# Opening of an eight-core attention and feed-forward kernel: the first sequence transposed on TensorE, ScalarE normalising, probabilities and stores regrouped

**Profile.** The page is one execution under the profiler, slowest core; times in us unless marked ns, Lnnn a source line. Parts: engine busy times, 40 slices in busy tenths (PEclk is TensorE's granted clock), DMA queues, the critical chain, the costliest instruction groups (busy, mean ns, idle before and its releaser), DMA issues.

```text
span 5830.1 us, 80833 instructions; the slowest of 8 cores (5822.2 to 5830.1 us)
## 1 busy us (share of the span) xinstructions
PE 5683.7 (97%) x30592; PEld 2864.6 (49%) x30592; DVE 1446.7 (25%) x3073; ACT 925.3 (16%) x2112; POOL 1304.6 (22%) x708
## 2 busy tenths in 40 slices
PE   3999999999999999999999999999999999999999
PEld 1566666666664444444444444444444444444444
DVE  4366655555553111111111111111111111111111
ACT  1233333333334000000110000000010000000000
POOL 0111111101112222222222222222222222222222
PEclk9999999999999999999999999999999999999999
DMA  9433424212235444755544475554446555444554
GB/s 247 142 131 130 140 84 113 80 65 84 70 89 178 147 159 143 217 187 204 181 151 155 146 213 191 203 177 156 151 151 208 195 200 179 159 146 156 177 197 148
DMA packets 290363, 911.30 MB, mean 156 GB/s; under 512 B 149696, under 2 KB 149696, under 8 KB 202944
## 3 DMA queue, kind: packets, MB, share of 16 engines
q1 hardware_dynamic: 257728, 839.00, 43.8%
q10 hardware_dynamic: 32256, 67.12, 3.1%
HBM read 805.39 MB, written 67.11 MB: 150 GB/s over the span
## 4 chain that ended last, share of the span: by engine, by line
PE 90%; DVE 4%; issue 3%; ACT 1%; DMA 1%; SPq 1%; DVEq 0%; ACTq 0%; POOL 0%; POOLq 0%
PE pu L434 42%; PE pu L449 21%; PE pu L362 11%; PE pu L462 8%; PE pu L374 5%; PE pt L399 2%; ACT arena L650 1%; PE pav L414 1%; PE ps L388 1%; DVE mx L527 1%; SPq L267 1%; DVE nms L531 1%; DVE arena L541 1%; DMA stage<-x 1%; DMA arena<-xn_h 0%
## 5 line engine op out<-in xcount | busy, mean ns | idle before, releaser
L434 PE MATMUL pu<-arena,ring 128*128 128x512 bf16 x11264 | 2437.0, 379 | 0.0
L346 POOL CAST ring<-stage 128x2048 bf16<-128x2048 f32 (+1 forms) x672 | 1245.1, 1853 | 4074.5 <-PE pu L434 1758.3
L434 PEld LDWEIGHTS pu<-arena,ring 128*128 128x128 bf16 x11264 | 1101.3, 98 | 1323.3 <-issue 0.2
L449 PE MATMUL pu<-arena,ring 128*128 128x512 bf16 x5632 | 1236.5, 379 | 0.0
L362 PE MATMUL pu<-arena,ring 128*128 128x512 bf16 x4096 | 931.4, 381 | 109.4 <-DMA arena<-xn_h 109.4
L449 PEld LDWEIGHTS pu<-arena,ring 128*128 128x128 bf16 x5632 | 551.1, 98 | 664.5
L569 DVE SCALAR_TENSOR_TENSOR arena<-pu,us_sb,arena 128x512 bf16<-128x512 f32 x352 | 264.3, 751 | 2078.5 <-PE pu L434 2067.9
L362 PEld LDWEIGHTS pu<-arena,ring 128*128 128x128 bf16 x4096 | 401.8, 98 | 565.3 <-issue 117.3
L669 ACT ACTIVATE arena<-pu,gs_sb 128x512 f32<-128x512 f32 x352 | 241.9, 687 | 2089.3 <-PE pu L434 2089.1
L374 PE MATMUL pu<-arena 128*128 128x256 bf16 x4096 | 489.0, 273 | 0.0
L462 PE MATMUL pu<-arena,ring 128*128 128x512 bf16 x2048 | 462.9, 379 | 0.0
(11 more groups left out here) (25 smaller groups left out, 1231.4 us busy)
## 6 DMA issues: line engine op xcount, KB each, us to landing
stage<-gu SPq DMA_DIRECT2D x352, 1024.0 KB, 6.0
stage<-dw SPq DMA_DIRECT2D x128, 1024.0 KB, 6.2
stage<-wqk SPq DMA_DIRECT2D x64, 1024.0 KB, 7.5
stage<-wo SPq DMA_DIRECT2D x64, 1024.0 KB, 7.1
stage<-dw SPq DMA_DIRECT2D x64, 768.0 KB, 6.0
stage<-x SPq DMA_DIRECT2D x32, 1024.0 KB, 8.8
stage<-wv SPq DMA_DIRECT2D x32, 1024.0 KB, 4.9
arena<-xtr SPq DMA_DIRECT2D x128, 256.0 KB, 7.5
```

The source lines that it names most:

```text
L346: gp.tensor_copy(ring[:, r % R, 0:cols], stage[:, slot, 0:cols]).then_inc(wcast, 1)
L434: mm = te.matmul(pu[2 * (u % 2) + which][:], wsl[:, 128 * hc:128 * (hc + 1)], bf(XNW[tc] + 512 * hc, 512), start=(hc == 0), stop=(hc == 15))
L449: mm = te.matmul(pu[2 * (u % 2)][:], ring[:, r_dn(w, hb, ic // 16) % R, 128 * (ic % 16):128 * (ic % 16 + 1)], bf(hdn(ic) + 512 * tc, 512), ...
```

**Old kernel.**

- median of 3 runs: 5830.73 us (5830.58 to 6000.77)
- profiled execution: own time, span: 5831.89 us, 5830.1 us
- granted TensorE clock, mean of each core: 0.998 to 0.999
- TensorE matmul busy: 5683.7 us (97%)
- VectorE busy: 1446.7 us (25%)
- GpSimd busy: 1304.6 us (22%)
- ScalarE busy: 925.3 us (16%)
- HBM read, written: 805.39 MB, 67.11 MB

**Task.**

```python
xn = layernorm(x)                                  # over 2048 features, x is [16, 2048, 2048]
q, k, v = xn @ Wq, xn @ Wk, xn @ Wv                # 16 heads of 128
scores = q @ k.T * 128**-0.5 + block_mask          # 64-token blocks, |bi - bj| <= 2
s = (softmax(scores) @ v) @ Wo
g = silu((silu(xn @ gate_w.T * gate_s) * (xn @ up_w.T * up_s)) @ down_w.T * down_s)
out = x + s * g
```

**Modification.** For the first sequence, ScalarE applies the normalisation (scale and bias per token), TensorE transposes each tile against the identity into the banks of `ps`, and VectorE moves the result into `XN`; a plain DMA stores the chunks for later reading as `xt_h`. The first six tiles have places of their own in memory not yet in use, and are loaded around the first weights. In the attention steps the exponentials are written into one of two `ATT` buffers and normalised in place, the transposed ones go to one of two `ATTT` buffers, outputs are stored every second step in place of every fourth, and the statistics of the second sequence stand between the row maximum and the normalising. Pair 7 runs chunk by chunk, so that each chunk of the second sequence can be loaded as its place falls free.

```diff
-EXP = 32768
-ATT = 33536
-OST = (34304, 35328)
+ATT = (32768, 33536)
+OST = (34304, 34816)
+ATTT = (35328, 36096)
-ATTT = 82176
+
+X0 = (4096, 12288, 20480, 28672, 73984, 78080)
...
-    return q % 8 == 0 or q == 15
+    return q % 8 == 0 or q % 8 == 7
...
-    o = [("x", t) for t in range(4)]
-    o += [("r", r_qk(0, 0)), ("r", r_qk(0, 1)), ("v", 0, 0), ("v", 0, 1), ("r", r_qk(0, 2)), ("r", r_qk(0, 3))]
-    o += [("x", t) for t in range(4, 16)]
+    o = [("r", r_qk(0, 0)), ("v", 0, 0), ("v", 0, 1), ("r", r_qk(0, 1)), ("r", r_qk(0, 2)), ("r", r_qk(0, 3))]
+    o += [("x", t) for t in range(6, 16)]
     for q in range(1, 16):
-        o += [("v", q, 0), ("v", q, 1)]
+        tiles = [("x", t) for t in range(16 + 4 * (q - 3), 20 + 4 * (q - 3))] if 3 <= q <= 6 else []
+        o += tiles[:1] + [("v", q, 0), ("v", q, 1)]
         for i in range(4):
-            if 3 <= q <= 6:
-                o.append(("x", 16 + 4 * (q - 3) + i))
-            o.append(("r", r_qk(q, i)))
+            o += [("r", r_qk(q, i))] + tiles[i + 1:i + 2]
     o += [("r", r) for r in range(64, 64 + 152 * NW)]
...
-    xn_h = dram("xn_h", [8, 512, DM], BF16, "Internal")
+    xn_h = dram("xn_h", [4, 512, DM], BF16, "Internal")
+    xt_h = dram("xt_h", [4, 128, 8192], BF16, "Internal")
...
-                    if prev[0] == "x":
+                    if prev[0] == "x" and prev[1] < 16:
                         sp.wait_ge(xn_done, prev[1] + 1)
+                    elif prev[0] == "x":
+                        sp.wait_ge(xn2_done, prev[1] - 15)
                     else:
...
+            def store_chunk(c):
+
+                sp.wait_ge(x_ev, 8 * (c + 1))
+                sp.dma_start(out=xt_h[c], in_=bf(XN[c], 8192)).then_inc(xt_st[c], 16)
+
             def transpose_chunk(cg):
                 for k in range(4):
-                    sp.wait_ge(xn_st[k], 16 * (cg + 1))
+                    sp.wait_ge(xn_st[k], 16 * (cg - 3))
                 if cg >= 5:
-                    sp.wait_ge(u_b, 128)
+                    sp.wait_ge(u_b, 112 + 4 * (cg - 4))
+                    sp.wait_ge(xt_st[cg - 5], 16)
                 sp.dma_start(out=bf(XN[cg % 5], 8192).rearrange("p (c t) -> p c t", t=512),
...
             def load_xnw(w):
                 for tc in range(2):
                     else:
                         sp.wait_ge(u_b, (128, 244)[tc])
-                    sp.dma_start(out=bf(XNW[tc], 8192).rearrange("p (c t) -> p c t", t=512),
-                                 in_=xn_h[2 * w + tc], transpose=True).then_inc(xnw_in[tc], 16)
+                    if w < 2:
+                        for c in range(4):
+                            sp.wait_ge(xt_st[c], 16)
+                        sp.dma_start(out=bf(XNW[tc], 8192), in_=xt_h[2 * w + tc]).then_inc(xnw_in[tc], 16)
+                    else:
+                        sp.dma_start(out=bf(XNW[tc], 8192).rearrange("p (c t) -> p c t", t=512),
+                                     in_=xn_h[2 * w + tc - 4], transpose=True).then_inc(xnw_in[tc], 16)
...
+            for t in range(4):
+                load_x0(t)
+                if t == 0:
+                    sp.dma_start(out=ident_sb[:], in_=ident).then_inc(id_in, 16)
             for n, item in enumerate(LOADS):
                 load_piece(n, item)
-                if item in (("x", 7), ("x", 11), ("x", 15)):
-                    transpose_chunk(item[1] // 4 - 1)
-                if item == ("v", 1, 1):
-                    transpose_chunk(3)
+                if item == ("r", r_qk(0, 1)):
+                    load_x0(4)
+                if item == ("r", r_qk(0, 2)):
+                    load_x0(5)
+                if item == ("x", 15):
+                    sp.dma_start(out=gs_sb[:], in_=gs).then_inc(c_in, 16)
+                    sp.dma_start(out=us_sb[:], in_=us).then_inc(c_in, 16)
+                    sp.dma_start(out=ds_sb[:], in_=ds).then_inc(c_in, 16)
+                for c in range(4):
+                    if item == ("r", r_qk(1 + c // 2, 1 + 2 * (c % 2))):
+                        store_chunk(c)
+                if item == ("r", r_qk(7, 3)):
+                    transpose_chunk(4)
                 if item == ("r", r_qk(8, 0)):
-                    transpose_chunk(4)
-                if item == ("r", r_qk(9, 0)):
                     for cg in range(5, 8):
                         transpose_chunk(cg)
-                    if item == ("r", r_gu(w, 10, 0)):
+                    if item == ("r", r_gu(w, 12, 0)):
...
+                    if q == 1:
+
+                        gp.wait_ge(xn_done, 4)
...
-                    te.wait_ge(xn_in[cg % 5], 16 * (cg // 5 + 1))
+                    if seq == 0:
+                        te.wait_ge(x_ev, 8 * (tc + 1))
+                    else:
+                        te.wait_ge(xn_in[cg % 5], 16)
...
-                for sl in range(2):
-                    for c in range(wd // 128):
-                        mm = te.transpose(pt[:, 384 * sl + 128 * c:384 * sl + 128 * (c + 1)],
-                                          bf(ATT + 384 * sl + 128 * c, 128), ident_sb[:])
+                for c in range(wd // 64):
+                    mm = te.transpose(pt[:, 128 * c:128 * (c + 1)], bf(ATT[a % 2] + 128 * c, 128), ident_sb[:])
...
+            def transpose_x(t):
+                te.wait_ge(xn_done, t + 1)
+                for half in range(2):
+                    if t:
+                        te.wait_ge(x_ev, 2 * t - 1 + half)
+                    for k in range(8):
+                        mm = te.transpose(ps[:, half, :].bitcast(BF16)[:, 128 * k:128 * (k + 1)],
+                                          bf(LNX[t % 2] + 1024 * half + 128 * k, 128), ident_sb[:])
+                    mm.then_inc(x_mm, 1)
+
+            te.wait_ge(id_in, 16)
+            for t in range(4):
+                transpose_x(t)
             for u in range(16):
                 qk_group(u)
                 v_group(u)
+                for t in ((4,), (5,), (6, 7))[u] if u < 3 else (u + 5,) if u < 11 else ():
+                    transpose_x(t)
...
+            def ln_stats(t, quarters):
+
...
+                if t >= 2 and 0 in quarters:
+                    ve.wait_ge(mv_done, t - 1)
+                for c in quarters:
+                    i = ve.bn_stats(bn6[t % 2][:, 6 * c:6 * (c + 1)], tile[:, 512 * c:512 * (c + 1)])
+                    if c == 3:
+                        i.then_inc(bn_done, 1)
+                        ve.wait_ge(bn_done, t + 1)
+                        if 2 <= t < 18:
+                            ve.wait_ge(xn_done, t - 1)
+                        elif t >= 18:
+                            ve.wait_ge(xn2_done, t - 17)
+                        ve.bn_aggr(mv[t % 2][:], bn6[t % 2][:]).then_inc(mv_done, 1)
+                        if t < 16:
+                            ve.wait_ge(mv_done, t + 1)
+                            ve.tensor_scalar(ngm[t % 2][:], mv[t % 2][:, 0:1], -1.0, None,
+                                             op0=ALU.mult).then_inc(ngm_done, 1)
             def ln_apply(t):
                 slot = POS[("x", t)] % NST
                 ve.wait_ge(rs_done, t + 1)
+                if t < 18:
+                    ve.wait_ge(x_mm, 32)
+                else:
+
+                    ve.wait_ge(xn_st[(t - 2) % 4], 16 * ((t - 18) // 4 + 1))
+                ve.tensor_scalar(bf(LNX[t % 2], 2048), stage[:, slot, :], mv[t % 2][:, 0:1], rstd[t % 2][:, 0:1],
+                                 op0=ALU.subtract, op1=ALU.mult).then_inc(xn2_done, 1)
+
+            def move_x(t):
+                for half in range(2):
+                    ve.wait_ge(x_mm, 2 * t + half + 1)
+                    ve.tensor_copy(
+                        bf(XN[t // 4], 8192).rearrange("p (c t) -> p c t", t=512)[:, 8 * half:8 * half + 8, 128 * (t % 4):128 * (t % 4 + 1)],
+                        ps[:, half, :].bitcast(BF16).rearrange("p (c t) -> p c t", t=128)).then_inc(x_ev, 1)
...
-                if a:
-                    ve.wait_ge(t_mm, a)
                 for sl in range(2):
-                    i = ve.tensor_scalar(bf(ATT + 384 * sl, wd), bf(EXP + 384 * sl, wd), inv[:, sl:sl + 1], None,
-                                         op0=ALU.mult)
+                    i = ve.tensor_scalar(bf(ATT[a % 2] + wd * sl, wd), bf(ATT[a % 2] + wd * sl, wd), inv[:, sl:sl + 1],
+                                         None, op0=ALU.mult)
...
-                if a:
-                    ve.wait_ge(av_mm, a)
-                ve.tensor_copy(bf(ATTT, 768).rearrange("p (s k) -> p s k", k=384)[:, :, 0:wd],
-                               pt[:, 0:768].rearrange("p (s k) -> p s k", k=384)[:, :, 0:wd]).then_inc(t_ev, 1)
+                if a >= 2:
...
-                k = (a // 4) % 2
+                k = (a // 2) % 2
                 ve.wait_ge(av_mm, a + 1)
-                if a % 4 == 0 and a >= 8:
-                    ve.wait_ge(ao_st[k], 16 * (a // 8))
```

(169 more changed lines are left out.)

22 lines of the change are left out of this document (7 added, 15 removed).

**Forecast.** TensorE, working in order, was taken to bound nearly the whole kernel. Attention starting 52 us earlier, with attention waits unchanged and pair 7's gain about offset, gave 5830.7 - 52 = 5779 us, range 5765 to 5801.

**Effect.** Run time went down by 0.57%.

| | before | after |
|---|---|---|
| median | 5834.14 us (9 runs) | 5804.75 us (9 runs) |
| ratio after to before | | 0.9943, 95% interval 0.9923 to 0.9963 |
| profiled execution: own time, span | 5831.89, 5830.1 us | 5800.9, 5799.4 us |
| span of the eight cores | 5822.2 to 5830.1 us | 5759.0 to 5799.4 us |
| TensorE matmul busy, slowest core | 5683.7 us | 5728.7 us |

What follows compares the result with a forecast made beforehand.

Steps and rivals of the forecast that it cites:

- The main cause: Opening: without the way through HBM, attention steps begin near 146 us instead of near 198 us, 52 us earlier.
- four groups done near 68 us: Opening: first group starts near 32 us, the next wait for tiles 4 to 7; four groups are done near 68 us.
- The rest: Opening after four groups: twelve groups 62 us, eight tile transposes 11 us at 1.3 us each, some 4 us low clock.
- the clock: Opening after the change: some 4 us lost at the low clock before the attention steps begin near 146 us.
- Nothing in the change touches the attention waits: Attention steps: TensorE's 31.3 us of waits for normalised probabilities, over 62 steps, stay; nothing in the change shortens them.
- Pair 7 and the attention parts: Pair 7 chunk by chunk may give 2 us; doubled stores and statistics ahead of normalising may cost about as much.
- The strongest way to the other side: Attention: late transposes make 256 steps wait some 0.9 us more, costing 230 us, ending near 6009 us; chance of slower 0.03.

**Why the prediction was right, and where it was not.**

The prediction said: TensorE bounds the kernel, the change removes its 109 us of waiting for transposed chunks, attention begins at 146 us in place of 198, nothing else moves, and the time is 5779 us (5765 to 5801). Measured was a ratio of 0.9943 (0.9923 to 0.9963), which on the 5830.7 us of before is 5797.5 us; the median was 5804.75 us. The kernel won 33 us (0.57%). The main cause is the earlier start of attention, 56 to 63 us on the six cores at the full clock; the slowest core kept 27 us of it. That the time still fell inside the range is partly luck: a larger gain in the opening and two losses that the forecast did not have cancel for the most part.

**The main cause is as forecast.** The opening no longer sends the normalised sequence through HBM, and attention begins at 135.7 us in place of 193.7 on core 0, 58 us earlier, and at 136.4 in place of 198.5 us on core 5, from whose rows the forecast was made. With the old opening put back and every other part of the change kept, the gain was gone: ratio 1.0013 (0.9990 to 1.0035). With only the tiles' own places and their load order taken away, attention began at 145.0 to 148.9 us, so these carry 9 to 14 us. Whether the rest is the way through HBM alone or in part the normalising moved to ScalarE was not parted.

**The opening was mis-sized by 10 us.** The prediction had four groups done near 68 us; the fourth ended at about 66. The rest was shorter than its 77 us: a tile transpose among dense matmuls took 0.9 us of TensorE's time (a group with one takes 6.10 us, without one 5.20), where 1.3 us had been worked out, and no low clock of 1.2 GHz came behind the fourth group on this core, where 4 us had been set. Together that makes the start 10 us earlier than the 146 us forecast.

**The step that failed is the clock.** The prediction gave the clock 4 us, for time at 1.2 GHz, and had no term for another level. On cores 6 and 7 the granted clock stood at 0.81 from 49.5 to 209 us, but for 3.4 us. Core 7 had won 40.6 us at the first scores and core 0 58.0, and by step 8 the two stood at 32.5 and 57.3: about 25 us given back by the one core that sets the metric. Cores without it and without the next item took 5757 to 5764 us, below the forecast range.

The Trainium skill's page "TensorE: Matmul & The Clock Gate", Part 1, section "Seeing it yourself", tells of a peak-current limiter that takes a whole die to 13/16 of the clock, 1.95 GHz, once three of its cores run dense matmuls, and holds it while the load lasts. The trace has the same level, 0.81. It differs in two things: here only two of a die's four cores were held (6 and 7, with 4 and 5 at 1.00), and they were let go near 209 us with the load going on. In a longer execution, of 6660 us, two cores of a die stood at 0.81 from 34 us and the other two from 1595 us.

What sets it off stays open. The new opening, with groups and loading interleaved, had cores at a mean clock of 0.990 to 0.995 in 6 of 14 executions over all its variants: 5 of 6 on the chip of the main measurement, none of 3 on a second chip, 1 of 5 on a third. On the first chip the kernel before took 5830.3 to 5834.1 us in five of nine executions, which leaves no room for it, and the other four were over 1% longer; so the record speaks for the new opening making it more frequent there, without showing why. It is not bound to that opening: on the second chip one of 11 executions of the kernel before (5853.6 us) and one of five with the old opening put back (5863.7 us) had four cores at 0.990 to 0.996. With all tile transposes ahead of the groups, so that the groups ran dense from 97 us with loading and normalising over, none of seven executions had a core under 0.998; but that was on the second chip, where the interleaved opening did not have it either. In the three traces that show its onset in the opening it came at 34 to 51 us, before the groups ran without a gap.

**"Nothing in the change touches the attention waits" failed too, by some 10 us on half of the cores.** The 30 us of waits for normalised probabilities stayed (30.1 before, 29.5 after, core 0). But every fourth x tile of the second sequence is now asked for only 4.3 us before VectorE wants its statistics, where the kernel before had 10.7 us or more everywhere, and a tile took 7 to 11 us to land. Two parts of the change did that: the first x tile of four stands ahead of the v pieces in the load order, and the normalising of a tile, which frees its stage slot, comes two attention steps later, its first statistics one step later. On one core of each pair the tile came up to 7 us late for VectorE, which held up the normalising of the probabilities by 5 us, and TensorE's clock fell to 1.2 GHz behind it. Core 1 lost 10 us in this way between steps 8 and 40. With the statistics moved back behind the outputs the wait stood in front of the values, and all cores took 5776.5 to 5796.6 us with none at 0.81, so that place was worth keeping. With the old load order of the tiles the time was 5771 to 5773 us and the ratio 0.9898 (0.9877 to 0.9919), against 5776 to 5801 us and 0.9921 (0.9898 to 0.9943) for the unchanged kernel beside it: the intervals overlap. Its cores were about 5 us faster, but tiles still came up to 6 us late on one core of each pair, and 13 us remained between partners. The time in hand was 4.5 us there, one attention step of 6.2 us less than the 10.7 us of the kernel before with the same order; a kernel with both put back was not run.

**Pair 7 and the attention parts** had been put at 2 us less an equal cost. Between steps 40 and 120 core 0 won 6.7 us (lead 57.3 to 64.0), and the eight cores 4 to 7 us. Which part of the change gives this was not tried. With the old opening it did not show in the time, as the waits for tiles took it back on the slowest cores.

The strongest way to the other side, every one of 256 steps waiting 0.9 us more, did not come: the steps beyond 120 keep their lead to 0.4 us.

**What to carry to other kernels.**

When an opening waits on a round trip through HBM that TensorE could replace, the gain is the difference in when the first dependent work starts: read that one time on several cores before and after, and follow the lead from there on. Look at the granted clock of every core, since the metric is the slowest: here two of eight gave back 25 of some 60 us. Where a ring of few slots serves two consumers, moving one load forward, or freeing a slot later, delays the load that needs the slot. So before such a change read the time in hand of every load, from its issue to its first use; here it fell from 10.7 to 4.3 us, with landings of 7 us on one partner core and 11 on the other.

**What the runs showed of the hardware that was not expected.**

- A granted clock of 0.81, steady over about 155 us, on two of the four cores of a die, beginning and ending on both within 0.3 us; it costs the core near 25 us.
- Partner cores differ by 11 to 16 us under the same program. Much of it goes with tiles: one of two gets the same 1 MB tile later (10.5 us from issue to landing on core 4 against 7.3 us on core 5, landing at 354 and 346 us). Which of the two it is changes from run to run.
- A wait of 5.2 us by TensorE was followed by transposes, scores and a q/k group at the 1.2 GHz level for part of them: the group took 5.05 us in place of 3.62, the transposes and scores ahead of it 0.6 us longer than a step earlier, so such a wait cost 2 us beyond its length.
- The statistics of a tile on VectorE and its normalising on ScalarE (2.09 us) overlap with matmuls without slowing them: the groups of the opening kept 3.62 and 1.91 us.
